# A two-layer attention and expert kernel: gate logits from raw rows with centred weights, the expert rows normalised on POOL

## The chip, the cores and the metric

The kernel runs on one core of a Trainium2 chip. The metric is the time of one execution on the device, in microseconds (us). TensorE is called PE here, VectorE DVE, ScalarE ACT, GpSimd POOL and SyncE SP, as the profile calls them.

## What is computed

The input x has 32 sequences of 64 tokens with 128 features, 2048 rows in all. Four residual parts follow one another: an attention by correlation, a layer of 8 experts of which each token takes the best 2, a masked attention, and a sum of adapters. The change lies where the first part ends and the expert layer begins (cut from the reference; `_layernorm` subtracts a row's mean and divides by the root of its variance):

```python
x = x + _L0_xattn_ref(_layernorm(x), ctx_1024, ctx_1024, ...)
x = x + _L0_ffn_ref(_layernorm(x), wg, w1, b1, w2, b2)

def _L0_ffn_ref(x, wg, w1, b1, w2, b2):        # xt: x as 2048 rows
    logits = xt @ wg                           # wg is 128 x 8
    scores = softmax(logits)
    gvals, gidx = top_k(scores, 2)
    ...                                        # a place in its expert for each choice
    disp = zeros.at[e_flat, p_flat].add(x_rep) # normalised rows, gathered by expert
    h = gelu(einsum('ecd,edh->ech', disp, w1) + b1)
    ...
```

So the normalised rows are used twice: for the logits, and as the rows that the experts read.

## The kernel before

The rows lie as 16 tiles of 128 rows, worked on in 8 groups of two tiles. Each engine runs its own hand-ordered program, and semaphores tie them together.

**The sweep.** The first attention, the normalisation and the logits are one software pipeline: at step k each engine does a stage of group k, another of group k-1, and so on, always in the same order, and each engine waits only where it needs another's result. The order within a step is:

- PE: transform of group k (L789, L790), transposes of the softmax weights of k-2 (L798), correlation of k-1 (L806, L807), inverse transform of k-3 (L816), spectrum of k-2 (L823), logits of k-6 (L829), projections of k (L838 to L849), transposes of the normalised rows of k-5 (L862), output product of k-3 (L871). From step 8 on there is no new group, and PE turns two groups of the context in each step instead (L778).
- DVE: top values of k-1 (MAX8, L1140), differences (L1143, L1145), aggregation of k-3 (L1133), picking (L1150), spectral product of k-2 (L1157), masked weights of k-1 (L1167), product q·k of k (L1175), normalised rows of k-4 (L1123), then of k-3 the new rows x1 (L1182), their statistics (L1186, L1189) and the variance plus epsilon (L1205).
- ACT: copies out of PE's banks and exponentials, the logits' copy of k-6 (L626) and that of the turned rows of k-5 (L650) among them.
- POOL: a bias added to the rows of k-2 (L506), the power -0.5 of the variances of k-3 (L510), and at steps 3 to 5 nine indirect DMAs for the adapters (L515, L519). What L506 of step k-1 makes, x1 of step k needs.
- SP: a DMA that writes the normalised rows of each group to memory (L460).

The turned rows and the logits share bank 7. So the transposes of a group (L862) wait until ACT has copied the logits before them (L626); these wait for the logits' product (L829), this for the copy of the turned rows (L650), and this for the transposes: a ring of four stations, once around for each group.

**Behind the sweep.** PE turns four weights (L885 to L891), ACT copies them out (L661), takes the exponential of the logits (L664) when DVE has subtracted the maximum (L1218), and spreads three bias columns (L667). PE then folds weights (L894 to L903), makes keys and values of three groups (L912 to L915), and counts the choices (L923, L924). DVE, which by then has the softmax and the best two (L1216 to L1236), goes on from the counts (L1258) to the places. POOL marks the places (L528), PE makes a table of them, and POOL gathers the experts' rows by it (L540). Eight experts and the last two parts follow.

## Time and profile before

| what | value |
|---|---|
| median of 3 runs | 253.9 us (253.2 to 256.18) |
| the profiled execution | 254.58 us |
| span of the profile, first to last instruction | 252.7 us |
| the sweep, roughly | from the start to 78.1 us |
| weights, softmax, places, table | 78.1 to 106.5 us |
| rows of the experts, experts, gathers, last parts | 106.5 us to the end |

Times in the rows below are microseconds from the first instruction. A timeline row is: start, duration, engine, line, operation, output <- inputs, count, and in brackets the idle time in front of it and who ended it. Matmuls and their weight loads overlap, and a row that merges several instructions has one duration for all of them. The granted clock of TensorE is 1.00 at 2.4 GHz and 0.50 at 1.2 GHz.

### The profile page before, as it was taken

The numbers are of one execution on the slowest core, as the hardware profiler recorded it, in microseconds if no ns is written. First come the engines' busy times: TensorE is split into PE (matmuls) and PEld (weight loads), VectorE is DVE, ScalarE is ACT, GpSimd is POOL, SyncE is SP. The second block draws the span as 40 slices with busy tenths as digits, with TensorE's granted clock in tenths as the row PEclk, the third lists the DMA queues.
The fourth block names the chain that finished last, engine by engine and source line by source line (L and its number), as shares of the span: only waits on it lengthen the run. The fifth ranks groups of instructions, "written<-read, shape, count | busy, mean of one in ns | idle before, by whom it ended". The sixth has DMA issues, their size and how long they took to land.

```text
span 252.7 us, 4003 instructions
## 1 busy us (share of the span) xinstructions
PE 189.7 (75%) x1112; PEld 146.7 (58%) x1112; DVE 143.7 (57%) x576; ACT 111.7 (44%) x304; POOL 117.7 (47%) x126
## 2 busy tenths in 40 slices
PE   6557999896885892558999999999016867778760
PEld 2556898795774782453786667777014545555540
DVE  3577789998874639540365634510134656778560
ACT  2548887664254173053345543346002445545430
POOL 4213048652030007877767778000277878882320
PEclk9999999999797598575999999999855599999997
DMA  6949952110010000021122322011121111221111
GB/s 221 262 116 352 305 208 66 42 42 25 21 42 23 0 3 1 0 52 55 42 73 73 83 80 68 21 41 42 52 52 45 49 42 43 63 65 31 42 30 34
DMA packets 19769, 18.35 MB, mean 73 GB/s; under 512 B 2545, under 2 KB 16167, under 8 KB 19623
## 3 DMA queue, kind: packets, MB, share of 16 engines
q1 hardware_dynamic: 17370, 13.40, 17.3%
q0 software_dynamic: 2368, 4.73, 7.3%
q8 instruction: 8, 0.13, 0.2%
q14 instruction: 11, 0.08, 0.1%
q10 hardware_dynamic: 12, 0.00, 0.0%
HBM read 13.93 MB, written 4.19 MB: 72 GB/s over the span
## 4 chain that ended last, share of the span: by engine, by line
PE 27%; POOL 21%; issue 17%; DVE 17%; DVEq 6%; SPq 4%; DMA 3%; ACT 2%; POOLq 0%; ACTq 0%
PE bank L959 12%; POOL y_all L551 11%; PE bank L969 11%; POOL rstd L561 5%; POOL h_g L528 4%; DVE picked L1150 2%; PE bank L950 2%; DVEq L1184 2%; DVE sv_g L1157 1%; DMA w_c<-in_L_ffn_weights 1%; DVE top L1140 1%; POOL xr_g L540 1%; DVEq L1161 1%; DVE qk_g L1175 1%; SPq L434 1%
## 5 line engine op out<-in xcount | busy, mean ns | idle before, releaser
L551 POOL DMA_INDIRECT y_all<-expert_rows_out,from_slot x32 | 30.7, 960 | 31.5 <-DMA expert_rows_out<-y_g 22.7
L540 POOL DMA_INDIRECT xr_g<-expert_rows_in,row_of x32 | 38.8, 1212 | 14.1 <-issue 7.9
L699 ACT ACTIVATE h_g<-bank,cols 128x512 f32<-128x512 f32 x32 | 22.0, 688 | 33.9 <-PE bank L959 33.9
L959 PE MATMUL bank<-xrT_g,w_g 128*128 128x512 f32 x64 | 31.4, 637 | 0.7 <-issue 0.7
L969 PE MATMUL bank<-w_all,h_g 128*128 (+1 forms) x256 | 29.9, 275 | 0.0
L969 PEld LDWEIGHTS bank<-w_all,h_g 128*128 128x128 f32 x256 | 29.3, 192 | 0.5 <-issue 0.5
L959 PEld LDWEIGHTS bank<-xrT_g,w_g 128*128 128x128 f32 x64 | 12.5, 206 | 14.2 <-issue 14.2
L510 POOL TENSOR_TENSOR rstd<-ve,cst 128x2 f32<-128x2 f32 x8 | 5.7, 709 | 30.6 <-DVE ve L1205 30.4
L528 POOL TENSOR_SCALAR h_g<-count,place 128x128 bf16<-128x128 bf16 x11 | 9.0, 836 | 20.4 <-DVE place L1277 20.4
L561 POOL TENSOR_TENSOR rstd<-ve,cst 128x6 f32<-128x6 f32 (+2 forms) x11 | 12.0, 1094 | 13.9 <-DVE ve L1438 13.7
L1306 DVE COPY w_g<-w_all 128x512 f32<-128x512 f32 x8 | 3.4, 427 | 25.8 <-PE bank L959 25.8
L994 PE MATMUL bank<-cst,x_all 128*128 128x128 f32 x16 | 4.2, 351 | 14.7 <-DVE x_all L1379 14.7
L1358 DVE TENSOR_TENSOR y_g<-bank,b_b 128x512 f32<-128x512 f32 x8 | 5.5, 691 | 16.4 <-PE bank L969 16.3
L1373 DVE SCALAR_TENSOR_TENSOR x_all<-y_all,gate,x_all 128x128 f32<-128x128 f32 x16 | 5.4, 350 | 15.3 <-DMA y_all<-expert_rows_out,from_slot 15.3
L994 PEld LDWEIGHTS bank<-cst,x_all 128*128 128x128 f32 x16 | 2.0, 164 | 17.5 <-issue 11.6
L679 ACT ACTIVATE kT_all<-bank,kb 128x256 f32<-128x256 f32 x8 | 3.8, 474 | 17.0 <-PE bank L915 17.0
L726 ACT ACTIVATE x2T_g<-bank 128x256 f32<-128x256 f32 x8 | 3.1, 384 | 17.2 <-PE bank L994 17.1
L1045 PE MATMUL bank<-vw_all,pT_g 128*128 128x256 f32 x32 | 9.6, 426 | 1.0 <-ACT pT_g L753 0.9
L806 PE MATMUL bank<-cst,qk_g 128*128 128x128 f32 x32 | 7.0, 300 | 3.9 <-DVE qk_g L1175 3.9
L494 POOL TENSOR_TENSOR rstd<-ve,cst 128x4 f32<-128x4 f32 (+1 forms) x3 | 3.7, 1230 | 12.9 <-DVE ve L1078 10.1
L718 ACT ACTIVATE square_g<-bank 128x128 f32<-128x128 f32 x16 | 4.3, 274 | 11.4 <-PE bank L1045 11.4
L1008 PE MATMUL bank<-kT_all,x2T_g 128*128 128x128 f32 x32 | 6.6, 342 | 3.4 <-DVE sc_g L1390 3.4
(247 smaller groups left out, 513.3 us busy)
## 6 DMA issues: line engine op xcount, KB each, us to landing
w_all<-in_L_ffn_w SPq DMA_DIRECT2D x1, 2048.0 KB, 9.7
expert_rows_out<-y_g SPq DMA_DIRECT2D x8, 256.0 KB, 2.3
mask_i<-in_mask_Bx1xS_ik SPq DMA_DIRECT2D x1, 1024.0 KB, 7.8
expert_rows_in<-xh_g SPq DMA_DIRECT2D x8, 128.0 KB, 1.8
out<-fin_g SPq DMA_DIRECT2D x8, 128.0 KB, 1.8
ctx_all<-in_ctx SPq DMA_DIRECT2D x1, 768.0 KB, 7.6
cst<-in_constants SPq DMA_DIRECT2D x1, 640.0 KB, 4.6
x_all<-in_x SPq DMA_DIRECT2D x2, 256.0 KB, 3.5
```

Of the source, the lines that this page charges most:

```text
L510: pool.tensor_tensor(rstd2[:], ve2[:], neghalf[:, 0:PER], ALU.pow).then_inc(s_rstd2_ok, 1)
L528: last = pool.tensor_scalar(hot_place[:, i, :], count16[:], place[:, i // TILES, i % TILES:i % TILES + 1], None, ALU.is_equal)
L540: pool.indirect_dma_start(out=xr_g[:, e % 2, c, :], out_offset=None, in_=xbuf, in_offset=bass.IndirectOffsetOnAxis(ap=row_of[:, e * SC + c ...
L551: pool.indirect_dma_start(out=y_all[:, t, k, :], out_offset=None, in_=ybuf, in_offset=bass.IndirectOffsetOnAxis(ap=from_slot[:, k, t:t + 1 ...
L561: pool.tensor_tensor(rstd3[:, rows, :], ve3[:, rows, :], neghalf[:, 0:3 * PER].rearrange("p (n t) -> p n t", n=3)[:, rows, :], ALU.pow).th ...
L699: act.activation(h_g[:, c, :], bank[1 + c][:, :], ACT.Gelu, bias=cols36[:, bass.ds(HC * e + c, 1)]).then_inc(s_gelu, 1)
L806: pe.matmul(bank[3][:, t * P:(t + 1) * P], qk_g[:, t, 0, :], c1, start=True, stop=False)
L959: pe.matmul(bank[1 + c][:, :], w1_g[:, c * P:(c + 1) * P], xrT_g[:], start=True, stop=True).then_inc(s_f1, 1)
L969: last = pe.matmul(bank[6][:, s * D:(s + 1) * D], h_g[:, c, s * P:(s + 1) * P], w2_all[:, bass.ds(e, 1), c, :].rearrange("p a d -> p (a d) ...
L994: last = pe.transpose(bank[0][:, t * P:(t + 1) * P], x1_all[:, PER * j + t, :], ident)
L1008: last = pe.matmul(bank[7][:, t * P:(t + 1) * P], x2T_g[:, t * P:(t + 1) * P], kT_all[:, PER * j + t, :], start=True, stop=True)
L1045: last = pe.matmul(bank[4 + 2 * (k - 1 & 1)][:, 2 * t * D:2 * (t + 1) * D], pT_g[:, t * P:(t + 1) * P], vw_all[:, PER * (j - 1) + t, :, :] ...
```

## The change

A layernorm followed by a product with wg equals the reciprocal deviation of the row times the product of the raw row with centred weights (I - 1/128) wg. The change uses this:

- PE makes the centred weights `wgc` once at step 3, from `centre`, a constant that is in the kernel already, and ACT copies them out.
- PE transposes the raw rows x1 instead of the normalised ones, one step earlier (k-4 at step k), and makes the logits from them, one step earlier as well (k-5). The sweep has 13 steps on PE and ACT instead of 14, and 11 on DVE instead of 12.
- Before the softmax DVE scales the 16 x 8 logits of each partition by the reciprocal deviations. For that the variances and deviations of all tiles are kept.
- POOL makes the normalised rows that the experts read, behind its power, in the same step: it waits for its own power, and for the write of the group before out of the same buffer.
- The work tile `sc_t` now lies in `bres`, which is free by then.

```diff
-        rstd2 = sb("rstd2", [P, PER])
+        rstd2 = sb("rstd2", [P, TILES])
...
+                    cols = bass.ds(PER * (j - 3), PER)
+                    pool.tensor_tensor(rstd2[:, cols], ve2[:, cols], neghalf[:, 0:PER], ALU.pow).then_inc(s_rstd2_ok, 1)
+                    pool.wait_ge(s_rstd2_ok, j - 2)
+                    if k > 3:
+                        pool.wait_ge(s_xh2_out, 16 * (j - 3))
+                    for t in range(PER):
+                        i = PER * (j - 3) + t
+                        last = pool.tensor_scalar(xh2_g[:, t, :], x1_all[:, i, :], mv2[:, i, 0:1], rstd2[:, i:i + 1],
+                                                  ALU.subtract, ALU.mult)
+                    last.then_inc(s_xh2, 1)
...
-                if on(k, 6):
-                    act.wait_ge(s_logit, j - 5)
-                    act.activation(tiles(lg_all, j - 6),
+                if on(k, 5):
+                    act.wait_ge(s_logit, j - 4)
+                    act.activation(tiles(lg_all, j - 5),
...
+                if k == 3:
+                    act.wait_ge(s_wgc, 1)
+                    act.activation(wgc[:], bank[7][:, GC:GC + EXPERTS], ACT.Copy).then_inc(s_wgc_ev, 1)
...
-                                         xT2_g[:, t * P:(t + 1) * P], wg_s[:], start=True, stop=True)
+                                         xT2_g[:, t * P:(t + 1) * P], wgc[:], start=True, stop=True)
...
+                if k == 3:
+                    pe.wait_ge(s_vo_ev, 1)
+                    pe.wait_ge(s_wg_in, 16)
+                    pe.matmul(bank[7][:, GC:GC + EXPERTS], centre, wg_s[:], start=True, stop=True).then_inc(s_wgc, 1)
+                if on(k, 4):
+                    pe.wait_ge(s_x1, j - 3)
...
-                        last = pe.transpose(bank[7][:, t * P:(t + 1) * P], xh2_g[:, t, :], ident)
+                    for t in range(PER):
+                        last = pe.transpose(bank[7][:, t * P:(t + 1) * P], x1_all[:, PER * (j - 4) + t, :], ident)
...
-                        v.wait_ge(s_rstd2_ok, j - 3)
-                        if k > 4:
-                            v.wait_ge(s_xT2, j - 4)
-                            v.wait_ge(s_xh2_out, 16 * (j - 4))
-                        for t in range(PER):
-                            last = v.tensor_scalar(xh2_g[:, t, :], x1_all[:, bass.ds(PER * (j - 4) + t, 1), :],
-                                                   mv2[:, t, 0:1], rstd2[:, t:t + 1], ALU.subtract, ALU.mult)
-                        last.then_inc(s_xh2, 1)
...
-            sweep(step, 4)
+            sweep(step, 3)
...
+            v.wait_ge(s_rstd2_ok, GROUPS)
             v.wait_ge(s_logit_ev, GROUPS)
+            v.tensor_tensor(lg_all[:], lg_all[:], whole(rstd2[:]), ALU.mult)
+            v.drain()
```

What this moves is seen best at three places. First POOL's program at steps 3 and 4, before (`xh2_g` are the normalised rows, `rstd2` the reciprocal deviations, `x_all` the rows with the bias):

```order
L510 TENSOR_TENSOR rstd2<-ve2,cst 128x2 [waits s_var2]
L515 DMA b_sel<-in_L1_ffn_b,ids_c 8x128 [waits s_aidx,s_ad_in]
L519 DMA a_rows<-in_L1_ffn_W,a_idx 128x128 x3
L506 TENSOR_TENSOR x_all<-x_all,vo_b 128x256 [waits s_xh]
L510 TENSOR_TENSOR rstd2<-ve2,cst 128x2 [waits s_var2]
```

And the same stretch with the change:

```order
L514 TENSOR_TENSOR rstd2<-ve2,cst 128x2 [waits s_var2]
L520 TENSOR_SCALAR xh2_g<-x1_all,mv2,rstd2 128x128 [waits s_rstd2_ok]
L520 TENSOR_SCALAR xh2_g<-x1_all,mv2,rstd2 128x128
L527 DMA b_sel<-in_L1_ffn_b,ids_c 8x128 [waits s_aidx,s_ad_in]
L531 DMA a_rows<-in_L1_ffn_W,a_idx 128x128 x3
L509 TENSOR_TENSOR x_all<-x_all,vo_b 128x256 [waits s_xh]
L514 TENSOR_TENSOR rstd2<-ve2,cst 128x2 [waits s_var2]
L520 TENSOR_SCALAR xh2_g<-x1_all,mv2,rstd2 128x128 [waits s_xh2_out,s_rstd2_ok]
```

The pair of normalisations stands in front of the indirect DMAs and of the bias (L506, now L509) that DVE's x1 of the next step needs.

Second the end of DVE's sweep and the begin of its softmax, before:

```order
L1182 TENSOR_TENSOR x1_all<-bank0,x_all 128x256 [waits s_xb,s_outp]
L1186 BN_STATS st2<-x1_all 128x6 x2
L1189 BN_AGGR mv2<-st2 128x2 x2
L1205 TENSOR_SCALAR ve2<-mv2 128x2
L1123 TENSOR_SCALAR xh2_g<-x1_all,mv2,rstd2 128x128 [waits s_xh2_out,s_xT2,s_rstd2_ok]
L1216 TENSOR_REDUCE col<-lg_all 128x16 [waits s_logit_ev]
L1218 TENSOR_TENSOR sc_a<-lg_all,col 128x128
```

With the change:

```order
L1187 TENSOR_TENSOR x1_all<-bank0,x_all 128x256 [waits s_xb,s_outp]
L1191 BN_STATS st2<-x1_all 128x6 x2
L1194 BN_AGGR mv2<-st2 128x2 x2
L1211 TENSOR_SCALAR ve2<-mv2 128x2
L1223 TENSOR_TENSOR lg_all<-lg_all,rstd2 128x128 [waits s_logit_ev,s_rstd2_ok]
L1225 TENSOR_REDUCE col<-lg_all 128x16
L1227 TENSOR_TENSOR sc_a<-lg_all,col 128x128
```

The pair L1123 is gone there as in every step, and one product over all the logits is new.

Third the end of PE's sweep, where the ring through bank 7 (turned rows `xT2_g`, logits) runs out, before:

```order
L778 MATMUL bank2<-cst,ctx_all 128x128 [waits s_ctxT_ev]
L829 MATMUL bank7<-wg_s,xT2_g 128x8 [waits s_xT2_ev]
L862 MATMUL bank7<-cst,xh2_g 128x128 [waits s_logit_ev,s_xh2]
L829 MATMUL bank7<-wg_s,xT2_g 128x8 [waits s_xT2_ev]
L885 MATMUL bank0<-cst,rows36 128x36 [waits s_x1,s_ctxT_ev,s_rows_in]
```

With the change:

```order
L879 MATMUL bank7<-cst,x1_all 128x128 [waits s_logit_ev,s_x1]
L793 MATMUL bank1<-cst,ctx_all 128x128 [waits s_ctxT_ev]
L793 MATMUL bank2<-cst,ctx_all 128x128 [waits s_ctxT_ev]
L842 MATMUL bank7<-wgc,xT2_g 128x8 [waits s_xT2_ev]
L902 MATMUL bank0<-cst,rows36 128x36 [waits s_x1,s_ctxT_ev,s_rows_in]
```

The last transposes now stand in front of the last turn of the context, and only one product of logits is left behind it.

## Rows read from the trace of the kernel before

**Rows 1.** Head of the page: busy time and share of each engine.

```profile
PE 189.7 (75%) x1112; PEld 146.7 (58%) x1112; DVE 143.7 (57%) x576; ACT 111.7 (44%) x304; POOL 117.7 (47%) x126
```

**Rows 2.** Busy time by stretch: us, PE, PEld, DVE, ACT, POOL, clock, DMA share, GB/s.

```profile
32.91:38.75 5.84, 5.68 (x45) 5.22 (x46) 5.25 (x27) 4.73 (x13) 3.52 (x4) 1.00 0.39 155
38.75:45.30 6.55, 6.05 (x47) 5.45 (x47) 6.14 (x29) 5.00 (x14) 5.30 (x7) 1.00 0.22 64
47.01:53.32 6.31, 6.24 (x51) 5.93 (x52) 5.90 (x29) 4.29 (x13) 3.65 (x4) 1.00 0.15 42
45.30:52.33 7.03, 6.42 (x52) 5.94 (x52) 6.62 (x29) 4.75 (x14) 4.76 (x6) 1.00 0.17 47
52.33:58.92 6.59, 5.60 (x44) 5.04 (x44) 6.18 (x29) 4.39 (x14) 1.57 (x2) 1.00 0.07 20
```

**Rows 3.** Timeline of PE and of DVE in the sweep's full steps.

```profile
47.01 0.46 PE L816 MATMUL bank<-cst,sv_g 128*128 128x128 f32 x2 [0.54 <-DVE x_all L1182]
...
34.59 0.61 DVE L1140 MAX8 top<-corr_g 128x8 f32<-128x64 f32 x4 [0.18 <-ACT corr_g L615]
45.17 1.36 DVE L1123 TENSOR_SCALAR xh_g<-x_all,mv,rstd 128x128 f32<-128x128 f32 x2
61.20 0.58 DVE L1140 MAX8 top<-corr_g 128x8 f32<-128x64 f32 x4
```

**Rows 4.** Timeline of all engines where the sweep ends.

```profile
75.40 0.61 PE L829 MATMUL bank<-wg_s,xT_g 128*128 128x8 f32 x4
76.61 0.44 PE L862 MATMUL bank<-cst,xh_g 128*128 128x128 f32 x2 [0.60 <-DVE xh_g L1123]
77.52 0.61 PE L829 MATMUL bank<-wg_s,xT_g 128*128 128x8 f32 x4 [0.47 <-ACT xT_g L650]
78.06 0.25 PE L885 MATMUL bank<-cst,rows 36*128 36x36 f32 x1
...
78.75 0.29 DVE L1218 TENSOR_TENSOR sc_a<-lg_all,col 128x128 f32<-128x128 f32 x1
79.05 0.60 ACT L661 ACTIVATE wT_g<-bank 128x512 f32<-128x512 f32 x1 [0.50 <-PE bank L891]
79.55 0.30 ACT L664 ACTIVATE sc_b<-sc_a 128x128 f32<-128x128 f32 x1
```

**Rows 5.** Behind the sweep: a busy stretch, then timeline of PE and DVE.

```profile
79.40:89.20 9.80, 7.32 (x26) 6.49 (x27) 5.83 (x19) 2.61 (x9) 0.00 (x0) 0.50 0.00 0
...
85.82 1.22 PE L912 MATMUL bank<-kT_all,w2c 128*128 128x256 f32 x2 [0.47 <-ACT wvb L673]
90.27 0.60 PE L912 MATMUL bank<-kT_all,w2c 128*128 128x256 f32 x2
91.99 0.69 DVE L1258 TENSOR_TENSOR_SCAN run_s<-cst,bank 128x256 f32<-128x256 f32 x1 [5.00 <-PE bank L924]
```

**Rows 6.** One line each: duration in ns, min/median/max, first and last start, form.

```profile
L528 POOL TENSOR_SCALAR h_g<-count,place x11: 596/703/1700, 96.3 to 104.7; 128x128 bf16<-128x128 bf16 x11
L1292 DVE TENSOR_SCALAR h_g<-count,place x21: 240/270/318, 99.3 to 102.7; 128x128 bf16<-128x128 bf16 x21
L1145 DVE TENSOR_TENSOR diff_g<-top x8: 167/190/699, 19.0 to 62.2; 128x16 f32<-128x16 f32 x8
L1205 DVE TENSOR_SCALAR ve<-mv x8: 168/169/620, 34.2 to 75.0; 128x2 f32<-128x2 f32 x8
L1123 DVE TENSOR_SCALAR xh_g<-x_all,mv,rstd x16: 333/342/740, 38.6 to 76.2; 128x128 f32<-128x128 f32 x16
```

**Rows 7.** Timeline of POOL at steps 3 to 8, and DVE's x1 of step 6.

```profile
34.41 0.71 POOL L510 TENSOR_TENSOR rstd<-ve,cst 128x2 f32<-128x2 f32 x1 [11.09 <-DVE ve L1205]
45.68 0.76 POOL L506 TENSOR_TENSOR x_all<-x_all,vo_b 128x256 f32<-128x256 f32 x1
61.96 0.90 POOL L506 TENSOR_TENSOR x_all<-x_all,vo_b 128x256 f32<-128x256 f32 x1
...
52.71 0.41 DVE L1182 TENSOR_TENSOR x_all<-bank,x_all 128x256 f32<-128x256 f32 x1
```

More of the change, by code:

```diff
@@ L140, in build @@
         wg_s = sb("wg_s", [P, EXPERTS])
+        wgc = sb("wgc", [P, EXPERTS])
         biasf = sb("biasf", [P, 3 * D])
@@ L156, in build @@
         st2 = sb("st2", [P, 2, 6])
-        mv2 = sb("mv2", [P, PER, 2])
-        ve2 = sb("ve2", [P, PER])
-        rstd2 = sb("rstd2", [P, PER])
+        mv2 = sb("mv2", [P, TILES, 2])
+        ve2 = sb("ve2", [P, TILES])
+        rstd2 = sb("rstd2", [P, TILES])
         xh_g = sb("xh_g", [P, PER, D])
@@ L181, in build @@
         sc_b = sb("sc_b", [P, TILES, EXPERTS])
-        sc_t = sb("sc_t", [P, TILES, EXPERTS])
+        sc_t = bres[:, 0:TILES * EXPERTS].rearrange("p (t e) -> p t e", e=EXPERTS)
         hot = sb("hot", [P, EXPERTS, 2, TILES], BF16)
@@ L302, in build @@
         s_marked_pool = sem("s_marked_pool")
+        s_wgc = sem("s_wgc")
+        s_wgc_ev = sem("s_wgc_ev")
         s_place = sem("s_place")
@@ L645, in step @@
                                    ACT.Copy).then_inc(s_v_ev, 1)
-                if on(k, 5):
-                    act.wait_ge(s_xT2, j - 4)
-                    if k > 5:
-                        act.wait_ge(s_logit, j - 5)
+                if k == 3:
+                    act.wait_ge(s_wgc, 1)
+                    act.activation(wgc[:], bank[7][:, GC:GC + EXPERTS], ACT.Copy).then_inc(s_wgc_ev, 1)
+                if on(k, 4):
+                    act.wait_ge(s_xT2, j - 3)
+                    if k > 4:
+                        act.wait_ge(s_logit, j - 4)
                     act.activation(xT2_g[:], bank[7][:, 0:GC], ACT.Copy).then_inc(s_xT2_ev, 1)
@@ L653, in step @@
                         turned_ctx(PER * (k - GROUPS) + i)
-            sweep(step, 6)
+            sweep(step, 5)
             act.wait_ge(s_cT, 1)
@@ L823, in step @@
                     pe.matmul(bank[5][:, 0:GC], fwd, sT_g[:], start=True, stop=True).then_inc(s_spec, 1)
-                if on(k, 6):
-                    pe.wait_ge(s_xT2_ev, j - 5)
-                    if k == 6:
-                        pe.wait_ge(s_wg_in, 16)
+                if on(k, 5):
+                    pe.wait_ge(s_xT2_ev, j - 4)
                     for t in range(PER):
                         last = pe.matmul(bank[7][:, GC + t * EXPERTS:GC + (t + 1) * EXPERTS],
-                                         xT2_g[:, t * P:(t + 1) * P], wg_s[:], start=True, stop=True)
+                                         xT2_g[:, t * P:(t + 1) * P], wgc[:], start=True, stop=True)
                     last.then_inc(s_logit, 1)
@@ L854, in step @@
                     pe.matmul(bank[7][:, 0:D], bvo_rep[:], wo0[:], start=True, stop=True).then_inc(s_vo, 1)
-                if on(k, 5):
-                    pe.wait_ge(s_xh2, j - 4)
-                    if k == 5:
-                        pe.wait_ge(s_vo_ev, 1)
+                if k == 3:
+                    pe.wait_ge(s_vo_ev, 1)
+                    pe.wait_ge(s_wg_in, 16)
+                    pe.matmul(bank[7][:, GC:GC + EXPERTS], centre, wg_s[:], start=True, stop=True).then_inc(s_wgc, 1)
+                if on(k, 4):
+                    pe.wait_ge(s_x1, j - 3)
+                    if k == 4:
+                        pe.wait_ge(s_wgc_ev, 1)
                     else:
-                        pe.wait_ge(s_logit_ev, j - 5)
+                        pe.wait_ge(s_logit_ev, j - 4)
                     for t in range(PER):
-                        last = pe.transpose(bank[7][:, t * P:(t + 1) * P], xh2_g[:, t, :], ident)
+                        last = pe.transpose(bank[7][:, t * P:(t + 1) * P], x1_all[:, PER * (j - 4) + t, :], ident)
                     last.then_inc(s_xT2, 1)
@@ L877, in step @@
                         turn_ctx(PER * (k - GROUPS) + i)
-            sweep(step, 6)
+            sweep(step, 5)
             pe.wait_ge(s_rows_in, 80)
@@ L1177, in step @@
                                         [P, PER, 2, D]), ALU.mult).then_inc(s_qk, 1)
-                normalise()
                 if on(k, 3):
@@ L1188, in step @@
                     for t in range(PER):
-                        v.bn_aggr(mv2[:, t, :], st2[:, t, :])
+                        v.bn_aggr(mv2[:, PER * (j - 3) + t, :], st2[:, t, :])
                 if k == 0:
@@ L1204, in step @@
                 if on(k, 3):
-                    v.tensor_scalar(ve2[:], mv2[:, :, 1], EPS, None, ALU.add).then_inc(s_var2, 1)
+                    cols = bass.ds(PER * (j - 3), PER)
+                    v.tensor_scalar(ve2[:, cols], mv2[:, cols, 1], EPS, None, ALU.add).then_inc(s_var2, 1)
                 if on(k, 1):
                     v.reciprocal(rs_all[:, bass.ds(j - 1, 1), :], ssum[:])
-            sweep(step, 4)
+            sweep(step, 3)
             def whole(ap):
                 return ap.unsqueeze(2).to_broadcast([P, TILES, EXPERTS])
+            v.wait_ge(s_rstd2_ok, GROUPS)
             v.wait_ge(s_logit_ev, GROUPS)
+            v.tensor_tensor(lg_all[:], lg_all[:], whole(rstd2[:]), ALU.mult)
+            v.drain()
             v.tensor_reduce(col[:, 0, :], lg_all[:], AX, ALU.max)
```

3 lines of the change are left out of this document (removed).

## The prediction

> **What bounds the kernel now.** I read the head of the page first: PE 75% busy, DVE 57%, POOL 47% [rows 1]. An average over unlike stages decides nothing, so the second look goes to the stage that the change touches, the sweep, cut where a step begins on PE, at the correlation L806. The busy times by stretch [rows 2] show five such cuts. The stretch from 32.91, a step whose DVE work holds no normalisation yet, takes 5.84 us, and PE is busy for 5.68 of it. The next three take 6.55, 7.03 and 6.59, and in them PE is not full any more (6.05, 6.42, 5.60). The reader is to see that something other than PE stretches these. The piece from 47.01 to 53.32 is the check: one whole step's PE work, turned rows and logits included, 6.31 us with PE busy for 6.24. So 6.31 is what a full step costs PE when nobody holds it up.
>
> The timelines [rows 3] say who does. PE stands 0.54 us at 47.01 for DVE's x1 (L1182). In front of that x1 stands the pair of normalisations L1123, which took 1.36 us there. At 34.59, where the pair was not yet in the program, DVE starts its MAX8 1.68 us after PE's correlation and waits for ACT's copy (0.18); at 61.20 it starts 2.28 us after the correlation of 58.92, and no wait is shown: DVE itself was late.
>
> At the sweep's end [rows 4] PE waits 0.60 us for the last pair L1123, turns the rows, waits for ACT's copy and makes the last logits at 77.52; only then come the weights (L885 at 78.06). Behind that PE's chain decides, not DVE's softmax: DVE waits 5.00 us for PE's counts at 91.99 [rows 5]. So what counts is when PE leaves the sweep, and a shift of that point passes on to the end: nothing behind it gets work from the change but one DVE product.
>
> **The change part by part.** *DVE loses its pair.* It is 2 x 0.342 us by the median, up to 0.740 for one [rows 6], in every step from 4 on. In the full steps the gain is capped by PE: the step from 38.75 becomes what the step from 45.30 is now, with logits and turned rows in it. I price both at 6.31 [rows 2]: 6.55 - 6.31 = 0.24 and 7.03 - 6.31 = 0.72. The step from 52.33 holds only 5.60 us of PE work, so DVE's chain bounds it; its floor is the 5.84 of the step without the pair, and a delay by POOL, which I keep, comes on top (0.51, below): 6.3 instead of 6.59, 0.29. Then MAX8 comes 1.68 instead of 2.28 us behind the correlation: 0.60. Together 1.85 us by 61.20. For the pairs of steps 8 to 10 I give nothing: from there the ring through bank 7 ends last, and DVE's x1 stands behind the output product, which PE issues behind the ring's transposes. The other end would be three pairs, 3 x 0.68 = 2.0.
>
> *One turn of the ring goes.* Turned rows and logits run one step earlier, so the last turn (logits at 75.40, transposes, copy, logits at 77.52 [rows 4]) falls away: 2.12 us.
>
> *What PE gets earlier.* The step from 32.91 now holds two transposes. A transpose pair is 0.44 us with its fill [rows 4], and PE had 0.16 us free there [rows 2]: I take 0.1 lost, between 0 and 0.3. The product that makes wgc at step 3 reads an eighth of the columns of a transpose, and ACT's copy of it is smaller than any other: 0.05. Both are paid once.
>
> *DVE's scaling.* One product over 128 elements a partition, as L1218 (0.29 us [rows 4]), and a drain. It delays the exponential L664, which the bias columns and then PE wait for. Now the subtraction ends at 79.04 and the exponential starts at 79.55, because ACT copies weights until then (L661 from 79.05): 0.5 us of cover for about 0.37 of delay, so nothing. Without that cover the 0.37 is the price. The wait for POOL's last power is new here, and the whole softmax is queued behind it. Today that power stands in front of the last pair, the transposes, a copy and the logits; with the change only in front of the scaling, while transposes, copy and logits run beside it. I take nothing; the other end is one pair on POOL, 1.4 us, if the power has to wait for one.
>
> *POOL gets the pair.* This operation on POOL stands in no row. The nearest is L528, a TENSOR_SCALAR of the same 128 elements, with one operation instead of two and half the bytes: 0.596 at least, 0.703 median, 1.700 at most [rows 6]. I take 0.7, so 1.4 for a pair, and keep 0.6 and 1.7 as ends. Queued behind the pair on POOL are the indirect DMAs of steps 3 to 5 and the bias L506 that x1 of the next step needs. From 34.41 to 46.44 POOL has no gap of its own [rows 7], so the bias of step 5 ends at 46.44 + 2 x 1.4 = 49.2. The x1 that needs it stands at 52.71 and would come at 51.7 (0.24 + 0.72 earlier): 2.5 us to spare, nothing. The adapter rows that the DMAs fetch are summed, and the normalised rows gathered, only from 106.5 on (the table above). The eight writes of these rows (SP, L460) are the same ones, a step earlier, and behind them on SP nothing is due before the experts; the wait for the write before stands in front of POOL's pair now, instead of DVE's. So POOL's pair is hidden by the distance to what needs it.
>
> *Two engines at one memory.* DVE's L1145 took 0.699 instead of 0.190 us where it fell into POOL's bias (last start 62.2, the bias runs from 61.96 for 0.90 [rows 6, 7]); L1205 once took 0.620 instead of 0.169: 0.51 and 0.45 lost. Against that, the 21 L1292 ran beside POOL's L528 from 99.3 on at 0.240 to 0.318 each [rows 6], never stopped for a whole POOL instruction. The new pair is of L528's kind, so I charge nothing more than the delays that are there. The Trainium skill's "GPSIMD Engine Reference", section 8 (Key points), says that POOL shares its SBUF interfaces with VectorE, in contention with instructions that use two ports or read two SBUF inputs; by it the pair would cost DVE time in each of the 8 groups. L1145 agrees with that sentence, L1292 less.
>
> **The sum.** 0.24 + 0.72 + 0.29 + 0.60 + 2.12 - 0.10 - 0.05 = 3.8 us. The profiled execution took 254.58 us, 1.9 of it around the span, so 250.8. It stands 0.7 above the median of the runs shown (253.9); the same saving there gives 250.1, which is the number I give.
>
> **The rivals.** All on the scale of the profiled execution, 0.7 lower on that of the runs.
>
> *Only the ring's turn comes.* DVE's pair made room that PE or new delays at other places fill. For it: PE has only 0.24 us to give in one of the steps. Against it: the waits at 47.01 and 61.20 name DVE. 254.58 - 2.1 = 252.5.
>
> *The clock gives more.* From 79.4 to 89.2 the granted clock was 0.50, 1.2 GHz, and PE was busy for 7.32 us; the same product L912 took 1.22 there and 0.60 at 90.27 [rows 5]. Before it fell, PE had stood for DVE and ACT in the ring's last turn (0.60 and 0.47 [rows 4]), and that turn goes. If the fall does not come at all, half of 7.32 goes with it, 3.7: 247.1. Against it: the wait for ACT's bias columns, in which PE idles as well, stays.
>
> *POOL becomes the bound.* The bias of step 5 binds x1 of step 6 where a pair takes over 2.6 us (51.7 less 46.44, halved), 1.3 for one instruction. At 1.7 each, L528's worst, it ends at 46.44 + 6.8 = 53.2, 1.5 late; the pair of step 5 can do the same once more to the step behind it: 250.8 + 3.0 = 253.8. Against it: that worst was beside DVE work of over a microsecond.
>
> *Slower than before: each pair stops DVE.* The mechanism is L1145's delay, with both of POOL's instructions in a row: 1.2 us a group at least. From 4 groups of 8 on (3.8 / 1.2 = 3.2) the gain is gone; with all 8 it is 250.8 + 9.6 = 260.4. Against it: L1292, and that much of DVE's work beside the pair reads PSUM.
>
> **How the numbers follow.** The forecast 0.50, only the ring's turn 0.15, the clock 0.17, POOL the bound 0.09, DVE stopped 0.06, another course 0.03. The number is the likeliest case's, 250.1, whose own range is 248.1 (the three pairs of steps 8 to 10 gained, 2.0) to 251.3 (two more delays of 0.5 beside POOL, the transposes at 0.3). To hold 8 in 10 the range takes in the clock's case and that of the ring alone: 246.5 to 253.0. About 2% is what a measurement of this kernel can tell from no change, 248.8 here: faster by over 2% are the clock's case and a part of the forecast's lower end, 0.17 + 0.08 = 0.25; slower by over 2% is the half of the last rival with nearly all groups hit, 0.03; the rest, 0.72, lies within.
>
> **What would show it.** The correlations of steps 6, 7 and 8 at about 45.2, 51.5 and 57.8, with PE hardly waiting in the first two. MAX8 of step 8 near 59.4 and waiting for ACT. The weights' transposes (L885 before) near 74.2 instead of 78.06, and every later mark of PE and POOL earlier by the same 3.8. POOL's pair at 1.2 to 1.5 us. Wrong it would be if x1 waits for POOL's bias, if DVE instructions beside the pair stand at 0.6 us or more in several steps, if the softmax's first product waits for POOL's power, or if the clock's stretch at 0.50 begins elsewhere or has another length.

## The result and the profile after

The kernel after took 246.72 us in the median of 4 runs (245.96 to 247.54), the kernel before 253.91: a ratio of 0.970, interval 0.963 to 0.977. That is 7.2 us, about twice the 3.8 of the forecast. The two profiled executions lie 8.1 apart (spans of 252.7 and 244.6). The time is at the low edge of the range, and its direction is the one that had a chance of 0.25.

The page of the profile after, the head and the group of POOL's pair, against [rows 1]:

```profile
PE 189.3 (77%) x1114; PEld 147.5 (60%) x1114; DVE 139.0 (57%) x561; ACT 111.4 (46%) x305; POOL 130.0 (53%) x142
...
L520 POOL TENSOR_SCALAR xh_g<-x_all,mv,rstd 128x128 f32<-128x128 f32 x16 | 12.9, 809 | 3.5 <-DMA expert_rows_in<-xh_g 3.0
```

DVE lost 4.7 us of work and POOL took up 12.3. Busy time by stretch (us, PE, PEld, DVE, ACT, POOL, clock, DMA share, GB/s), cut at the correlations of steps 4 to 8, with a piece of the first stretch at half clock behind the sweep as the last row, against [rows 2] and [rows 5]:

```profile
32.95:38.80 5.85, 5.82 (x48) 5.42 (x48) 5.26 (x27) 4.81 (x14) 3.71 (x5) 1.00 0.51 198
38.80:44.81 6.01, 6.01 (x52) 5.88 (x52) 5.37 (x27) 4.77 (x15) 5.26 (x7) 1.00 0.12 35
44.81:51.03 6.22, 6.15 (x53) 5.83 (x51) 5.41 (x27) 5.19 (x15) 5.35 (x6) 1.00 0.19 55
51.03:57.01 5.98, 5.50 (x43) 5.00 (x43) 5.36 (x27) 3.97 (x13) 5.32 (x7) 1.00 0.14 44
73.75:83.63 9.88, 7.45 (x26) 6.60 (x27) 5.93 (x19) 2.68 (x10) 1.57 (x2) 0.50 0.05 13
```

Three steps went from 6.55, 7.03 and 6.59 us to 6.01, 6.22 and 5.98; the step ahead of them, with two transposes more, stayed at 5.85. The timelines of PE and DVE (start, duration, engine, line, operation, in brackets the idle time and who ended it), against [rows 3], [rows 4] and [rows 5]:

```profile
57.01 0.49 PE L821 MATMUL bank<-cst,qk_g 128*128 128x128 f32 x2 [0.28 <-DVE qk_g L1181]
60.56 0.41 PE L879 MATMUL bank<-cst,x_all 128*128 128x128 f32 x2 [0.72 <-ACT lg_all L638]
72.39 0.22 PE L902 MATMUL bank<-cst,rows 36*128 36x36 f32 x1
75.07 0.80 PE L911 MATMUL bank<-cst,wT_g 128*128 128x128 f32 x2 [1.75 <-ACT spread L682]
85.91 0.27 PE L940 MATMUL bank<-hot,before 128*128 128x256 bf16 x1
...
58.69 0.61 DVE L1146 MAX8 top<-corr_g 128x8 f32<-128x64 f32 x4 [0.15 <-ACT corr_g L627]
59.72 0.17 DVE L1151 TENSOR_TENSOR diff_g<-top 128x16 f32<-128x16 f32 x1
65.48 0.40 DVE L1139 TENSOR_TENSOR agg_g<-bank,rs_all 128x256 f32<-128x256 f32 x1
72.73 0.29 DVE L1223 TENSOR_TENSOR lg_all<-lg_all,rstd 128x128 f32<-128x128 f32 x1 [1.35 <-ACT lg_all L638]
```

MAX8 of step 8 came 2.5 us earlier than in [rows 3] and now waits for ACT. The turn of the weights (L902) came 5.67 earlier than L885 in [rows 4], and so did PE's counts, 13.52 us behind it in both kernels. The new scaling L1223 starts when ACT's copy of the logits ends, not held by POOL. The last 2.4 us of the profiles' distance lie behind the counts.

Who waits in the full steps is told by one view that was not read before the forecast: the waits of DVE from 38.7 to 61.5 (who waited for whom: total, times, longest). In the kernel before it has one row, and nobody's result in it:

```profile
DVE ve L1205 <- issue: 0.4, 1, 0.4
```

In the kernel after:

```profile
DVE top L1146 <- ACT corr_g L627: 0.9, 4, 0.4
```

So before, DVE never waited for another engine through all the full steps: it was their bound. After, it waits for ACT once a step, and in the step from 38.80 PE is busy all the time (6.01 of 6.01).

### The profile page after: what moved, and what is told of

Same layout as the page of the kernel before. It is cut to its first block, busy times and chain, and to the rows that moved or that the text cites. A ratio compares the mean times of both kernels' runs of the same rounds, so it can differ in the third digit from the quotient of the medians.

```text
span 244.6 us, 4011 instructions
## 1 busy us (share of the span) xinstructions
PE 189.3 (77%) x1114; PEld 147.5 (60%) x1114; DVE 139.0 (57%) x561; ACT 111.4 (46%) x305; POOL 130.0 (53%) x142
## 4 chain that ended last, share of the span: by engine, by line
POOL 32%; PE 26%; issue 17%; DVE 9%; DMA 5%; SPq 4%; DVEq 2%; ACT 1%; POOLq 0%; ACTq 0%
PE bank L976 12%; POOL y_all L563 12%; PE bank L986 12%; POOL xh_g L520 5%; POOL rstd L573 5%; POOL h_g L540 4%; POOL a_rows L531 3%; DMA expert_rows_in<-xh_g 2%; POOL rstd L514 2%; PE bank L967 2%; DMA w_c<-in_L_ffn_weights 1%; SPq L437 1%; POOL xr_g L552 1%; POOL x_all L509 1%; DMA xr_g<-expert_rows_in,row_of 1%
## 5 line engine op out<-in xcount | busy, mean ns | idle before, releaser
L552 POOL DMA_INDIRECT xr_g<-expert_rows_in,row_of x32 | 38.7, 1209 | 12.7 <-issue 8.2
L976 PE MATMUL bank<-xrT_g,w_g 128*128 128x512 f32 x64 | 30.4, 620 | 0.7 <-issue 0.7
L520 POOL TENSOR_SCALAR xh_g<-x_all,mv,rstd 128x128 f32<-128x128 f32 x16 | 12.9, 809 | 3.5 <-DMA expert_rows_in<-xh_g 3.0
L514 POOL TENSOR_TENSOR rstd<-ve,cst 128x2 f32<-128x2 f32 x8 | 6.2, 769 | 13.8 <-DVE ve L1211 13.7
L531 POOL DMA_INDIRECT a_rows<-in_L_ffn_W,a_idx x8 | 8.2, 1020 | 2.2 <-issue 2.2
```

Source lines behind the costliest of these rows:

```text
L514: pool.tensor_tensor(rstd2[:, cols], ve2[:, cols], neghalf[:, 0:PER], ALU.pow).then_inc(s_rstd2_ok, 1)
L520: last = pool.tensor_scalar(xh2_g[:, t, :], x1_all[:, i, :], mv2[:, i, 0:1], rstd2[:, i:i + 1], ALU.subtract, ALU.mult)
L531: pool.indirect_dma_start(out=a_rows[:, i, :], out_offset=None, in_=WA.rearrange("a o d -> (a o) d"), in_offset=bass.IndirectOffsetOnAxis( ...
L552: pool.indirect_dma_start(out=xr_g[:, e % 2, c, :], out_offset=None, in_=xbuf, in_offset=bass.IndirectOffsetOnAxis(ap=row_of[:, e * SC + c ...
L976: pe.matmul(bank[1 + c][:, :], w1_g[:, c * P:(c + 1) * P], xrT_g[:], start=True, stop=True).then_inc(s_f1, 1)
```

## Experiments

One table holds the marks of all runs. Their programs start up to half a microsecond apart, so the marks count from the correlation of step 4. "Rest" is from the turn of the weights to the end of the span. The median of the kernel before was between 254.4 and 254.9 us beside these runs.

| kernel | MAX8 of step 8 | turn of the weights | rest | time, us (median, or a single run) |
|---|---|---|---|---|
| before | 28.29 | 45.15 | 174.6 | 253.9 |
| after | 25.74 | 39.44 | 172.2 | 246.7 |
| before, second run | 28.29 | 48.60 | 173.7 | 257.7 |
| after, second run | 25.72 | 39.42 | 172.5 | 247.2 |
| ring_only | 28.28 | 43.62 | 174.6 | 252.6 |
| pair_only | 25.86 | 44.54 | 174.7 | 253.4 |
| before_fill_tail | 28.30 | 45.17 | 172.1 | 252.7 |
| pair_full_steps | 29.03 | 42.76 | 173.4 | 250.5 |
| pair_last_steps | 25.74 | 41.40 | 173.3 | 249.9 |
| no_pool_pair | 26.29 | 40.10 | 172.9 | 247.8 |
| before_fill_all | 28.31 | 45.18 | 168.7 | 248.7 |
| ring_fill_all | 28.30 | 43.09 | 167.8 | 247.0 |
| pair_fill_all | 25.87 | 44.74 | 169.1 | 248.5 |
| after_fill_all | 25.73 | 39.44 | 167.5 | 241.7 |

**The same programs again.**

> The kernel before, unchanged, for a second profile. Two marks are read: the turn of the weights (L885, 78.06 us in the first profile) and what follows it to the end of the span (174.6 us). Theory one, the gain that I had not forecast is work taken out of the sweep: both marks repeat within 0.3 us. Theory two, a good part of it is TensorE's clock falling and rising at other moments: the part behind the mark differs from 174.6 by a microsecond or more between two executions of one and the same program, and then towards the 172.2 of the changed kernel in some of them.

> The changed kernel, unchanged, for a second profile. First profile: turn of the weights (L902) at 72.39 us, 172.2 us behind it. Theory one: both repeat within 0.3 us. Theory two: the part behind the mark moves by a microsecond or more, with the stretches at 0.50.

Up to MAX8 of step 8 both repeat to 0.02 us. The kernel after repeats behind it as well (turn of the weights to 0.02, rest to 0.3 us), the kernel before does not. In its second run the clock stood at 0.50 (1.2 GHz) from 70.7 on, after PE had stood 1.24 us for DVE's aggregation, and the turn of the weights came at 82.07 instead of 78.06. Timeline of PE there, a turn of the context (L778) at 1.06 instead of 0.60 us:

```profile
69.94 0.71 PE L871 MATMUL bank<-wo,agg_g 128*128 128x128 f32 x4 [1.24 <-DVE agg_g L1133]
...
77.91 1.06 PE L778 MATMUL bank<-cst,ctx_all 128*128 128x128 f32 x4
...
82.07 0.32 PE L885 MATMUL bank<-cst,rows 36*128 36x36 f32 x1
```

**The two halves alone.** ring_only turns raw rows and scales the logits, but DVE keeps its pair. pair_only moves the pair to POOL, and PE still turns the normalised rows, a step later:

```diff
 ring_only, against after
 (POOL)  -  pool.tensor_scalar(xh2_g[:, t, :], x1_all[:, i, :], mv2[:, i, 0:1], rstd2[:, i:i + 1], ...)
 (DVE)   +  if on(k, 4): v.tensor_scalar(xh2_g[:, t, :], x1_all[:, i, :], mv2[:, i, 0:1], rstd2[:, i:i + 1], ...)
 pair_only, against before
 (DVE)   -  normalise()
 (POOL)  +  pool.wait_ge(s_xh2_out, 16 * (j - 3))
 (POOL)  +  pool.tensor_scalar(xh2_g[:, (j - 3) % 2, t, :], x1_all[:, i, :], mv2[:, i, 0:1], rstd2[:, i:i + 1], ...)
```

> The change without its move to POOL: logits from raw rows with centred weights, one step earlier, but DVE still makes the normalised rows, at its old place and step. So only the ring's turn is saved. Theory one (DVE's pair costs 2.5 us by MAX8 of step 8 and about 1 us in the steps behind it, the ring 2.1): MAX8 of step 8 stays near 61.2, the turn of the weights comes at 75.9 to 76.3, the time is 251.5 to 252. Theory two (the pair is hidden and the shift of the clock gives the rest): the turn of the weights at 72.5 to 74, the time below 249.

> The other half alone: POOL makes the normalised rows, into two buffers, and PE still turns these for the logits, with the old weights, in 14 steps. POOL's pair now stands on the way to the last logits. Theory one: MAX8 of step 8 at 58.7 to 59.0 as in the changed kernel; at the end POOL's last pair (1.6 us where DVE's takes 0.6) holds back the last transposes: turn of the weights 75 to 76, time 250.5 to 252. Theory two: MAX8 of step 8 above 60, and a time near that of before, 253 to 254.

They gave 0.988 (0.982 to 0.995) and 0.992 (0.989 to 0.996) of the kernel before, 2.3 and 1.5 us, against 7.2 for both together. Theory one had MAX8 of step 8 about right in both (61.59 and 58.54 us), but both turns of the weights came later than it said (76.93 and 77.22 us). Either the clock in the sweep's tail made the difference, since it fell to 0.50 at 64.8 for 3.4 us and again at 75.0 in the one and at 71.1 in the other, or the halves need each other.

**The clock in the tail.** Filler products of ones, whose result nobody reads, stand in PE's waits (the main places; how many stand in the sweep's tail differs a little from kernel to kernel):

```diff
+ def fill(n, b=0):
+     for _ in range(n):
+         pe.matmul(bank[b][:, 0:GC].rearrange("p (a b) -> p a b", b=P), ones16[:],
+                   ones16[:].unsqueeze(1).to_broadcast([P, 2, P]), start=True, stop=True)
  before_fill_tail: ahead of the turned rows of steps 8 to 12
+     fill({8: 13, 9: 2, 10: 2, 11: 2, 12: 4}.get(k, 0), 0 if k == GROUPS else 3)
  the _all kernels: ahead of the products that wait for ACT's copies of the weights
+ fill(12, 3)   ...   fill(4, 3)   ...   fill(3, 3)
  and ahead of and behind the turned rows of the first expert
+ fill(18)   ...   fill(6)
```

> The kernel before, unchanged but for filler products (bf16 ones by ones, 256 columns, about 0.11 us each at full clock) on TensorE in the places of the sweep's tail where PE stands and waits: 5 and 2 ahead of the turned p rows of steps 8 and 9, 13, 2, 2, 2 and 4 ahead of the turned rows of steps 8 to 12, 3 ahead of the last logits. Each is a little shorter than the wait it stands in, and no result uses them. Theory A, the granted clock in the sweep's tail is what made the two halves of the change worth more together than apart: with PE kept busy the stretch at 0.50 (65.8 to 69.0 in the first profile of the kernel before, 70.2 and on in the second) does not come, the turn of the weights falls at 76 to 77 instead of 78.1 and 82.1, and the time is 2 to 4 us below the kernel before. Theory B, only the waits themselves count: the marks stay where they were, the turn of the weights at 78 or later, and the time is that of the kernel before or up to 1 us longer by fillers that overrun their wait.

The clock stayed at 1.00 until 82.4, and yet the turn of the weights came at 78.08, as in the first profile. Timeline of PE:

```profile
69.39 0.71 PE L881 MATMUL bank<-wo,agg_g 128*128 128x128 f32 x4 [1.24 <-DVE agg_g L1143]
...
78.08 0.25 PE L895 MATMUL bank<-cst,rows 36*128 36x36 f32 x1
```

The half clock from 65.5 to 68.9 of the first profile had cost nothing at that mark: PE finished sooner here, and stood 1.24 us for DVE's aggregation instead. The gain, 0.994 (0.990 to 0.998), lies behind the sweep. So theory A fell for the distance between the two profiles.

**The same with the clock held.** The fillers in all four kernels:

> The kernel after with the same kind of filler products in PE's waits of the sweep's tail (steps 8 to 11), in its three waits for the weights' copies behind the sweep (12, 4 and 3 of them) and in the wait for the first expert's rows (18 ahead of the turned rows, 6 behind). Theory A, the clock falls because PE stood idle before: the stretches at 0.50 (73.8 to 83.6 and 107.8 to 111 in the profile after) do not come; the counts stand near 82.7 instead of 85.9, the first expert's product takes 3.6 instead of 5.2 us, and the time is 242 to 244 us against 246.7. Theory B, the fall behind the sweep has another cause, such as the products of the sweep themselves: it comes all the same, fillers at half clock overrun their waits by 1 to 2 us, and the time is 246.5 to 249.

> The kernel before with filler products on TensorE at all the places of the run on the kernel after: the sweep's tail, the three waits for the weights' copies, the wait for the first expert's rows. With the clock held at 1.00 in these places, the two kernels differ by the change's own work alone. Theory A, the change is worth 5.7 us of its own (the two profiles' distance from the correlation of step 4 to the turn of the weights, 45.15 against 39.44) and the clock gave the rest by where its falls lay: turn of the weights at 78 as before, the stretch behind it as in the kernel after with fillers (167.5 us from there to the end), time 247 to 248, 5.5 to 6 us above that kernel's 241.7. Theory B, the change is worth what was forecast, 3.8, and the rest is clock in the tail too: 245.5. Theory C, the fillers help only with the change in place: 251 or more.

> Only the shorter ring (DVE keeps its pair), with the fillers at the same places. Theory A, with the clock held the ring's turn is worth its 2.0 to 2.1: turn of the weights 43.1 behind the correlation of step 4, time 245 to 246, 2 us below the kernel before with fillers. Theory B, the ring alone is worth less also at a steady clock, because DVE's pair of the last steps stands in the way: 43.6 or more, and under 1.5 us.

> Only the move of the pair to POOL (PE still turns the normalised rows, one step later), with the fillers at the same places. Theory A: the full steps and step 8 give their 3.6 us as in the kernel after (output product of step 9 at 33.1 behind the correlation of step 4), and PE's waits for POOL's pairs of the last two groups give back 1 to 1.5 of them; turn of the weights 42 to 43, time 244.5 to 246. So the halves, 2.0 and 2.1 to 2.6, fall short of the whole 5.7 by the wait for POOL, which turning raw rows takes away. Theory B, the halves fell short by the clock alone: with fillers they add up, turn of the weights at 41.5 and 243.7.

In after_fill_all the clock held in the stretch from the turn of the weights to the counts, which took 10.26 us instead of 13.52, and the first expert's product took 3.67 instead of the kernel after's 5.20. It held in that stretch of before_fill_all and ring_fill_all too (10.28 and 10.56), but not in pair_fill_all, where it stood at 0.50 from 78.4 to 81.8 (11.22). A stretch and the timeline of PE of after_fill_all:

```profile
71.88:82.14 10.26, 9.49 (x67) 7.96 (x67) 6.80 (x22) 5.21 (x16) 1.58 (x3) 1.00 0.09 26
...
104.19 3.67 PE L989 MATMUL bank<-xrT_g,w_g 128*128 128x512 f32 x8
```

The medians of before, ring, pair and after with fillers are 248.7, 247.0, 248.5 and 241.7. With fillers in both, before and after differ by 7.0 us, as much as without, and by 5.74 at the turn of the weights (5.71 without). So the clock is not where the gain up to that mark comes from, and the halves still don't add up: 1.8 and 0.2 by the time, 2.09 and 0.44 by the turn of the weights. The time of before_fill_all is 0.7 us above what its theory A gave. The 2.09 is what theory A had for ring_fill_all; its time is 1 us above. Of pair_fill_all's expectations only the output product of step 9 came (33.2 behind the correlation of step 4, 33.1 expected). Its output product of step 10 stands 3.43 us earlier than in before_fill_all, but the turn of the weights only 0.44. The timelines of PE and POOL show where 3.0 us went back:

```profile
71.66 0.44 PE L882 MATMUL bank<-cst,y_g 128*128 128x128 f32 x2 [0.42 <-POOL y_g L518]
76.02 0.44 PE L882 MATMUL bank<-cst,y_g 128*128 128x128 f32 x2 [1.95 <-POOL y_g L518]
77.47 0.25 PE L905 MATMUL bank<-cst,rows 36*128 36x36 f32 x1
...
70.03 1.58 POOL L518 TENSOR_SCALAR y_g<-x_all,mv,rstd 128x128 f32<-128x128 f32 x2 [0.54 <-DMA expert_rows_in<-y_g]
74.39 1.58 POOL L518 TENSOR_SCALAR y_g<-x_all,mv,rstd 128x128 f32<-128x128 f32 x2 [2.10 <-DMA expert_rows_in<-y_g]
```

POOL's last pair waits 2.10 us for the write of earlier rows and takes 1.58, and PE's transposes wait for it. Where raw rows are turned, nothing on PE's path waits for POOL's pair: it is off the path only if the rows that PE turns are not its result. How much the halves need each other is open, though. The wait in this kernel's edit is for the group just before, whose rows lie in the other of the two buffers. The write out of the last pair's own buffer is the one that the pair at 70.03 waited for, so it had landed by then. With a wait for its own buffer alone the last pair could have started about 2.1 us earlier. What the whole has beyond the two halves at the turn of the weights is 3.2 us as run (5.74 less 2.09 and 0.44), and by this estimate about 1.1 with the shorter wait; that version was not run.

**DVE's pair put back.**

```diff
+ if 4 <= k <= 7:            (pair_last_steps: 8 <= k <= 10)
+     v.tensor_scalar((sc_a, sc_b)[t][:].rearrange("p t e -> p (t e)"), x1_all[:, i, :], mv2[:, i, 0:1], ve2[:, i:i + 1], ...)
```

> The kernel after with a spare pair of DVE instructions (the same two TENSOR_SCALARs of 128x128 that DVE lost, at their old place, into scratch that nothing reads) in steps 4 to 7, so that DVE has the old load in the full steps alone. As the forecast had it, the full steps are worth 0.24 + 0.72 + 0.29 + 0.60 = 1.85 us by MAX8 of step 8: MAX8 at 60.5 instead of 58.7, and the time 248.6. If the full steps were worth what the two profiles show (2.5), MAX8 comes at 61.2 and the time is 249.2. If their load also sets whether the clock falls in the sweep's tail, there is a stretch at 0.50 between 62 and 72 and the time is 250 or more. If PE was the cap and the pair is hidden, MAX8 stays within 0.5 of 58.7 and the time at 247.

> The kernel after with the same spare pair of DVE instructions in steps 8 to 10 alone. As the forecast had it, these pairs were worth nothing, since the ring through bank 7 ends last there: the turn of the weights stays at 72.4 to 72.8 and the time at 246.7. The rival, which gives each pair its 0.68 us because DVE's aggregation and x1 stand on the path there: up to 2.0 us, the turn of the weights at 73.5 to 74.5 and the time at 247.8 to 248.7; with a fall of the clock in the tail, more.

The time was 250.5 us (ratio 0.985, 0.977 to 0.993) and 249.9 (0.982, 0.976 to 0.988). With pairs in the full steps MAX8 of step 8 came 3.29 us later, more than any expectation and more than the 2.55 between the two profiles; behind it all is as in the kernel after (13.73 us to the weights, 13.70 there). The rows of DVE suggest why it is more: beside POOL's indirect DMAs and bias single instructions take far longer here (L1151 1.25 us at 41.87, 0.17 in the kernel after), so this run is no exact price of the pair. Busy time by stretch, cut at the correlations of steps 5 to 8:

```profile
38.94:46.09 7.15, 6.54 (x52) 5.94 (x52) 6.74 (x29) 5.16 (x16) 6.24 (x8) 1.00 0.11 32
46.09:53.22 7.13, 6.54 (x51) 5.92 (x51) 6.72 (x29) 4.97 (x15) 6.21 (x8) 1.00 0.16 46
53.22:59.88 6.66, 5.52 (x44) 5.01 (x44) 6.25 (x29) 4.43 (x13) 5.28 (x7) 1.00 0.22 61
```

The same PE work as after now takes over 7 us, and "PE busy" rose from 6.01 to 6.54 with it. With the pairs of steps 8 to 10, which the forecast gave nothing, the turn of the weights came 1.96 us later. PE stands for the aggregation of step 9, which comes behind the pair of step 8 on DVE (0.73 us in the kernel after). Timeline of PE in pair_last_steps, then the same products in the kernel after:

```profile
66.40 1.11 PE L888 MATMUL bank<-wo,agg_g 128*128 128x128 f32 x4 [1.24 <-DVE agg_g L1139]
67.30 1.06 PE L793 MATMUL bank<-cst,ctx_all 128*128 128x128 f32 x4
70.79 0.41 PE L879 MATMUL bank<-cst,x_all 128*128 128x128 f32 x2 [0.36 <-ACT lg_all L638]
74.28 0.22 PE L902 MATMUL bank<-cst,rows 36*128 36x36 f32 x1
...
65.94 0.71 PE L888 MATMUL bank<-wo,agg_g 128*128 128x128 f32 x4 [0.73 <-DVE agg_g L1139]
66.48 0.60 PE L793 MATMUL bank<-cst,ctx_all 128*128 128x128 f32 x4
68.69 0.41 PE L879 MATMUL bank<-cst,x_all 128*128 128x128 f32 x2 [0.36 <-ACT lg_all L638]
```

The output product comes 0.53 us later, counted from the correlation of step 4: that is the pair of step 8. From it to the next transposes PE then takes 4.39 us instead of 2.75, because the granted clock stood at 0.50 from 66.6 to 70.0; 0.21 came back later. So most of the 1.96 is a fall of the clock in this run, and the pairs of steps 9 and 10 have no price of their own here.

**Without POOL's pair.**

```diff
 (SP)    -  sp.wait_ge(s_xh2, j + 1);  sp.dma_start(tiles(rows, j), xh2_g[:])
 (SP)    +  sp.wait_ge(s_x1, j + 1);   sp.dma_start(tiles(rows, j), tiles(x1_all, j))
 (POOL)  -  the wait for the power, the wait for the write, the two tensor_scalar
```

> The kernel after without POOL's pair: the raw rows are written out for the experts instead, so that the normalisation of the rows for the experts is left out of the computation. If POOL's pair is hidden, as forecast, the marks of the sweep stay (MAX8 of step 8 25.7 behind the correlation of step 4, turn of the weights 39.4) and the time is 246 to 247.5. If the pair costs DVE time at the shared memory, 0.5 us or more in each of 8 groups: MAX8 of step 8 one to two us earlier, and 243 to 245.

Neither: MAX8 of step 8 came 0.55 us and the turn of the weights 0.66 us later without it. The time was 0.974 of the kernel before (0.970 to 0.978), which is not apart from the 0.970 of the kernel after (0.963 to 0.977). DVE instructions of 0.41 to 0.43 us now take twice as long beside POOL's bias. Timelines of DVE and POOL:

```profile
49.50 0.89 DVE L1165 SCALAR_TENSOR_TENSOR s_g<-picked,exp_g 128x256 f32<-128x256 f32 x1
53.40 0.84 DVE L1141 TENSOR_TENSOR diff_g<-corr_g,top 128x256 f32<-128x256 f32 x1
59.65 0.82 DVE L1141 TENSOR_TENSOR diff_g<-corr_g,top 128x256 f32<-128x256 f32 x1
...
49.37 0.73 POOL L509 TENSOR_TENSOR x_all<-x_all,vo_b 128x256 f32<-128x256 f32 x1
53.24 0.71 POOL L509 TENSOR_TENSOR x_all<-x_all,vo_b 128x256 f32<-128x256 f32 x1
59.46 0.73 POOL L509 TENSOR_TENSOR x_all<-x_all,vo_b 128x256 f32<-128x256 f32 x1
```

The same instruction of DVE in the kernel after (L1173 there), once beside the bias and once beside the pair:

```profile
49.78 0.60 DVE L1173 SCALAR_TENSOR_TENSOR s_g<-picked,exp_g 128x256 f32<-128x256 f32 x1
61.85 0.41 DVE L1173 SCALAR_TENSOR_TENSOR s_g<-picked,exp_g 128x256 f32<-128x256 f32 x1
...
49.35 0.74 POOL L509 TENSOR_TENSOR x_all<-x_all,vo_b 128x256 f32<-128x256 f32 x1
60.69 1.57 POOL L520 TENSOR_SCALAR xh_g<-x_all,mv,rstd 128x128 f32<-128x128 f32 x2 [0.81 <-DMA expert_rows_in<-xh_g]
```

POOL's pair holds the bias back to a place where DVE is less disturbed. That its bias, not its pair, stops DVE is read from the rows of three kernels; the bias itself was not taken away.

## Why the prediction was wrong

What gives way was named rightly: DVE's pair in the full steps and one turn of the ring. What would cap the gain was not, so two terms of the sum came out too small, and a third part of the difference was in no term.

| term of the sum, us | forecast | measured |
|---|---|---|
| step from 38.75 | 0.24 | 0.54 |
| step from 45.30 | 0.72 | 0.81 |
| step from 52.33 | 0.29 | 0.61 |
| MAX8 behind the correlation | 0.60 | 0.60 |
| pair of step 8, with L1145 | 0 | 0.95 |
| ring's turn, and what else lies ahead of the weights | 2.12 | 2.2 |
| transposes and wgc | -0.15 | 0.0 (the step from 32.91 is 5.85 instead of 5.84) |
| behind the counts | 0 | 2.4 in the profiles |

(The product for wgc reads 8 of a transpose's 128 columns, a sixteenth and not "an eighth"; nothing hangs on it.)

**The full steps: the step that failed is "In the full steps the gain is capped by PE", at 6.31.** The 6.31 was a stretch of the kernel before with "PE busy for 6.24". But that stretch was DVE's: pair_full_steps stretched the same work from 6.01 to 7.15 us, and PE's busy time went up by half a microsecond. The kernel before has the place in its timelines, where PE shows no wait:

```profile
51.88 0.38 PE L798 MATMUL bank<-cst,s_g 128*128 128x128 f32 x2
52.33 0.49 PE L806 MATMUL bank<-cst,qk_g 128*128 128x128 f32 x2
...
51.60 0.67 DVE L1175 TENSOR_TENSOR qk_g<-q_g,bank 128x512 f32<-128x512 f32 x1
```

The two transposes (L798) take 0.45 us until the correlation starts, which needs DVE's product of 52.27; in the kernel after the same two take 0.22 (44.59 to 44.81). That is 0.23 of the 0.30 by which 6.31 exceeds 6.01. Busy time measured beside a slower engine is no floor. Of three steps the forecast took 1.25, and 1.96 came.

**"A delay by POOL, which I keep."** It went. L1145, at most 0.699 us in [rows 6], did not once leave 0.17 after, where it is L1151. Two lines of the kernel after, duration in ns (min/median/max, first and last start, form):

```profile
L1151 DVE TENSOR_TENSOR diff_g<-top x8: 168/168/170, 19.1 to 59.7; 128x16 f32<-128x16 f32 x8
...
L520 POOL TENSOR_SCALAR xh_g<-x_all,mv,rstd x16: 776/794/1082, 35.3 to 74.7; 128x128 f32<-128x128 f32 x16
```

The forecast looked at what the pair does to DVE and found rightly that it does little. It asked of the bias, behind the pair in POOL's queue, only whether it comes too late, not which DVE instruction it would then run beside; in no_pool_pair, where the bias comes sooner, the turn of the weights comes 0.66 us later. The bias still holds DVE at other places of the kernel after (L1173 above, and L1211 takes 0.59 us at 68.08 and 0.17 at 65.32). By the Trainium skill's "GPSIMD Engine Reference", section 8 (Key points), POOL is in contention with DVE instructions with two SBUF inputs or in a two-port mode. The delays of L1145, L1141 and L1165 agree (whether L1211, with its one input, ran in such a mode no row shows); what the sentence does not tell, and the rows of L1173 do, is that POOL's two-input bias did it and its one-input pair did not.

**"For the pairs of steps 8 to 10 I give nothing."** The reason given, that x1 stands behind the output product, holds for steps 9 and 10. In step 8 it is the aggregation of step 9 that DVE reaches later, and PE's output product waits for it. Timeline of DVE in the kernel before:

```profile
62.20 0.70 DVE L1145 TENSOR_TENSOR diff_g<-top 128x16 f32<-128x16 f32 x1
...
65.12 0.59 DVE L1123 TENSOR_SCALAR xh_g<-x_all,mv,rstd 128x128 f32<-128x128 f32 x2
...
68.94 0.40 DVE L1133 TENSOR_TENSOR agg_g<-bank,rs_all 128x256 f32<-128x256 f32 x1
```

From MAX8 to that aggregation it was 7.74 us before and 6.79 after: the pair's 0.52 until the next start and L1145's 0.53, less 0.10 that came in elsewhere. pair_last_steps has the same place in PE's timeline: the pair of step 8 alone holds the output product of step 9 back by 0.53. The 1.96 of that run is near the 2.0 that the prediction named as the other end, but by chance: most of it is the clock.

**Right were** the ring's turn (2.12 forecast, 2.09 in ring_fill_all); the scaling, hidden (13.52 us from the weights to the counts in both); the power, which POOL finished before the logits were there; POOL's pair, 0.8 an instruction between the ends 0.6 and 1.7 (1.57 for a pair, a little over the 1.2 to 1.5 named as a sign), with nothing of its queue waited for by PE. The rivals of POOL as the bound and of DVE stopped did not come.

**The clock's rival** was priced well and its condition judged well. The fall came 1.1 us behind the turn of the weights in both kernels, 0.1 to 0.2 us into the wait of 1.75 us for ACT's copy that its "against" named. With fillers in the sweep's tail alone it came 4.3 us behind that mark, and with fillers in that wait and the next two as well the clock stayed at 1.00 up to the counts, which gives 3.3 (13.52 less 10.26), 3.7 forecast. So it is chance that the measured 246.7 stands next to this rival's 246.4 (247.1 less 0.7): the fall that it takes away came at full length. The Trainium skill's "TensorE: Matmul & The Clock Gate", Part 1, has it that activity releases the throttle; the fillers agree, with 1.00 in that stretch against a mean of 0.62.

**Behind the counts** "every later mark earlier by the same 3.8" failed. Of the 2.4 us in the two profiles, 1.43 is the time from the first expert's turned rows to the second's (7.83 before, 6.40 after): the granted clock was 0.50 from 113.3 to 120.1 there, and only from 107.6 to 111.0 after. The second run of the kernel before takes 6.33, and with fillers the two kernels take 4.84 and 5.02 there, so it is the clock, and not work of the change. Another 0.6 is the stretch in which the table is built, from PE's first product for it to the start of the last four; it takes 4.76 us in the first run of the kernel before, in ring_only and in before_fill_all, and 4.17 or 4.18 in all others, the second run of the kernel before among them. So about 2 us of the profiles' distance come and go between two executions of one program. What decides either of them stays open.

## What to carry to other kernels

Before capping a gain by an engine's busy time, ask in the view of waits which engine never waits in that stage: a busy share that was measured beside a slower engine is no floor for the engine. When work moves to another engine, look at what it pushes back in that engine's queue, and whether anything on the path still reads its result; a move and the edit that takes its result off the path can be worth more together than apart. And before a run is taken as the price of an edit, compare the granted clock stretch by stretch: in pair_last_steps a fall of 3.4 us made 0.53 look like 1.96. Where a kernel has short stands of TensorE, cheap products in them are worth a trial: they brought the kernel after from 246.7 to 241.7 us, the fastest version here, 0.951 of the kernel before (0.946 to 0.957).
